# Reordering VectorE's two instruction streams in the six lead steps of a two-layer kernel

**Trace summary.** One profiled execution on the slowest core, in us unless ns is written; L12 is line 12 of the kernel. 1 busy time (PEld: TensorE's weight loads), 2 busy tenths in 40 slices (PEclk: granted clock), 3 DMA queues, 4 the chain that ended last, 5 costly groups with the idle time before them and its releaser, 6 DMA issues. The chain is left out here.

```text
span 4304.9 us, 93044 instructions
## 1 busy us (share of the span) xinstructions
PE 3666.5 (85%) x35913; PEld 2508.3 (58%) x35913; DVE 2836.9 (66%) x6271; ACT 2061.5 (48%) x4689; POOL 1055.2 (25%) x1502
## 2 busy tenths in 40 slices
PE   3989889798998979889798897979889798898976
PEld 1556566565655656566565555656556565555644
DVE  4657666676766667666676766767666676666654
ACT  1545545354553545545354453545545355454522
POOL 4050501405032050411405032050411405023010
PEclk8999989899998989989899998989989899998986
DMA  2000000000000000000000000000000000000000
GB/s 60 6 6 2 1 9 2 9 2 6 4 1 9 2 9 2 1 9 2 9 2 3 7 1 9 2 9 2 1 9 2 9 2 1 10 1 6 2 3 3
DMA packets 32340, 25.27 MB, mean 6 GB/s; under 512 B 4368, under 2 KB 30544, under 8 KB 31856
## 3 DMA queue, kind: packets, MB, share of 16 engines
q1 hardware_dynamic: 31856, 18.72, 1.5%
HBM read 14.52 MB, written 4.19 MB: 4 GB/s over the span
## 5 line engine op out<-in xcount | busy, mean ns | idle before, releaser
L535 ACT ACTIVATE ATT<-PS,NMX 128x512 f32<-128x512 f32 x1024 | 693.6, 683 | 692.8 <-DVE NMX L755 692.1
L755 DVE TENSOR_REDUCE NMX<-PS 128x1 f32<-128x512 f32 x1024 | 653.8, 680 | 365.6 <-PE PS L991 365.1
L991 PE MATMUL PS<-QKT 64*128 64x512 f32 x2048 | 625.0, 691 | 160.7 <-issue 83.3
L998 PEld LDWEIGHTS PS<-ID,ATT 128*128 128x128 f32 x4096 | 458.2, 145 | 502.7 <-issue 474.5
L998 PE MATMUL PS<-ID,ATT 128*128 128x128 f32 x4096 | 597.7, 288 | 78.0 <-ACT CXT L523 72.9
L469 POOL COPY GSIL<-REC 128x512 f32<-128x512 f32 x128 | 78.4, 612 | 2268.6 <-DVE REC L752 2268.6
L1012 PE MATMUL PS<-ATT,VE 128*64 128x128 f32 x8192 | 572.6, 283 | 15.0 <-DVE CXT L747 15.0
L1012 PEld LDWEIGHTS PS<-ATT,VE 128*64 128x64 f32 x8192 | 454.9, 141 | 86.1 <-issue 77.9
L615 ACT ACTIVATE WATT<-WATT 128x512 f32<-128x512 f32 x256 | 161.5, 631 | 535.6 <-DVE WATT L861 384.4
L763 DVE COPY ATT<-PS 128x512 f32<-128x512 f32 x512 | 350.0, 684 | 51.6 <-PE PS L998 49.9
L991 PEld LDWEIGHTS PS<-QKT 64*128 64x128 f32 x2048 | 172.3, 200 | 279.2 <-issue 183.0
(11 more groups left out here) (196 smaller groups left out, 6272.3 us busy)
## 6 DMA issues: line engine op xcount, KB each, us to landing
X<-in_x SPq DMA_DIRECT2D x32, 256.0 KB, 2.9
out<-X1B SPq DMA_DIRECT2D x16, 256.0 KB, 2.2
WQKV<-in_wqkv SPq DMA_DIRECT2D x1, 768.0 KB, 4.8
WG<-in_wg_t SPq DMA_DIRECT2D x1, 576.0 KB, 6.5
WU<-in_wu_t SPq DMA_DIRECT2D x1, 576.0 KB, 7.4
WD<-in_wd_t SPq DMA_DIRECT2D x1, 576.0 KB, 7.8
WO<-in_wo_t SPq DMA_DIRECT2D x1, 512.0 KB, 5.2
W<-in_w SPq DMA_DIRECT2D x2, 256.0 KB, 4.0
```

Source lines behind the costliest of these rows:

```text
L535: act.activation(PR[:, u % NP, :], PS[:, plan.bank("scores", u), :], ACT.Exp, bias=NMX[:, u:u + 1], accum_out=SUM[:, u:u + 1]).then_inc(s. ...
L755: dv.tensor_reduce(NMX[:, u:u + 1], PS[:, plan.bank("scores", u), :], AX.X, ALU.max, negate=True).then_inc(s.neg_max, 1)
L991: pe.matmul(PS[:, banks[half], :], QKT[rows, g, j % 2, t * P:(t + 1) * P], QKT[rows, g, 2, :], start=True, stop=True).then_inc(s.s_psum, 1)
L998: last = pe.transpose(PS[:, bank, k * P:(k + 1) * P], PR[:, v % NP, k * P:(k + 1) * P], ID[:, :])
```

**Timings so far.**

| | before |
|---|---|
| median time | 4299.52 us |
| profiled execution's own time | 4306.93 us |
| its span | 4304.9 us |
| TensorE (PE) matmul busy | 3666.5 us, 85% |
| TensorE weight load (PEld) busy | 2508.3 us, 58% |
| VectorE (DVE) busy | 2836.9 us, 66% |
| ScalarE (ACT) busy | 2061.5 us, 48% |
| GpSimd (POOL) busy | 1055.2 us, 25% |
| mean granted TensorE clock | 0.929 of full |

**Reference program.**

```python
x = L0_attn_inputs                                   # (16, 512, 128)
xn = _layernorm(x)
s = _L0_attn_ref(xn, ...)      # 16 query heads, 4 key/value heads, DH 64, RMS norm, rope, full softmax over 512 keys
g = _silu(_L0_ffn_ref(xn, ...))  # mixture of 16 experts, 4 of them per token, and a shared one
x = x + s * g
xn = _layernorm(x)
s = _L1_attn_ref(xn, ...)      # layernorm again, 16 heads of 8, softmax in windows of 64, then gelu MLP
g = _silu(_L1_ffn_ref(xn, ...))  # three linear layers with blockwise FP4 quantise/dequantise
x = x + s * g
```

**Modification.**

`both` gets an argument `lead`. In the first `lead` steps the portion of `layer1` that came ahead of `layer0`'s first part comes after it, right before the second portion of `layer1`. Only VectorE's call passes it, with `LEAD // 2` = 6; the other engines' streams stay as they were. No instruction is added, removed or resized.

```diff
-        def both(layer0, layer1):
+        def both(layer0, layer1, lead=0):
             n = 0
             while layer0 is not None or layer1 is not None:
-                if n < STEPS and layer1 is not None and next(layer1, OVER) == OVER:
+                later = n < lead
+                if not later and n < STEPS and layer1 is not None and next(layer1, OVER) == OVER:
                     layer1 = None
                 if layer0 is not None:
                     said = next(layer0, OVER)
                     if said == OVER:
                         layer0 = None
+                if later and layer1 is not None and next(layer1, OVER) == OVER:
+                    layer1 = None
                 if layer1 is not None and n < STEPS and next(layer1, OVER) == OVER:
                     layer1 = None
                 if layer0 is not None and said == MID:
                     next(layer0)
...
-                    both(layer0() if b0 is not None or nxt is not None else None, layer1() if b1_ is not None else None)
+                    both(layer0() if b0 is not None or nxt is not None else None, layer1() if b1_ is not None else None,
+                         LEAD // 2)
```

**Outcome.** The edit cost 2.4% of the run time.

The changed kernel takes 4399.91 us (median, 4394.65 to 4404.91), the kernel before 4296.65 us beside it (4289.5 to 4303.23; the three executions of above and one more): 103.3 us more, ratio 1.0241, 95% interval 1.0219 to 1.0262. The profiled execution has a span of 4402.9 us (before 4304.9), its mean granted clock is 0.927 (before 0.929).

What follows compares the result with a forecast made beforehand. TensorE, nearly back to back from step 3, was taken to be held by when VectorE lets it go on. Delays of 1.2 + 1.8 + 1.8 + 1.2 = 6.0 us a pass, 90 us over 15 passes, gave 4389 us, range 4345 to 4415.

Steps and rivals of the forecast that it cites:

- this wait: Steps 3 and 4, second layer: the query matmul needs the first QP copy, now later; TensorE waits 1.8 us in each step.
- The maxima gain nothing in steps 3 to 5: Step 3, VectorE: the maxima already waited 1.16 us for TensorE's scores, so moving them ahead gains nothing.
- The first steps: Steps 0 to 2: XL's normalisation stands behind a copy waiting for TensorE's transposes, so XL's transposes come 1.2 us later.
- 0.9 us won by earlier maxima: Step 1: maxima no longer behind a normalisation and statistics start about 1 us earlier; 0.9 us is taken off XL's delay.
- Step 5: Both value tiles are copied behind the maxima; the windowed scores wait for the second, some 1.2 us later.
- The sum: Whole pass: 1.2 + 1.8 + 1.8 + 1.2 = 6.0 us, over 15 passes with both layers 90 us.
- little to take it back: After the delays in a pass: a busy TensorE has little to recover them with, so the 90 us stay.

**Why the prediction was right, and where a step of it was not.**

**The main cause.** TensorE's second and fourth query matmul of the second layer (steps 3 and 4) have to wait until VectorE has copied the query tile before them out of the one PSUM bank that they share, and the new order puts this copy behind two maxima and a copy of the first layer. The prediction put this wait at 1.8 us, twice a pass. The trace shows 1.61 us of idle TensorE, 30 times, and starts that slip by 1.77 us each, 53 us over 15 passes. With the new order in steps 3 and 4 alone the kernel took 48.9 us more than before. With the new order everywhere and a second bank for the query tiles it took 65.2 us less than the changed kernel, and the second bank gave the kernel before nothing (ratio 1.0001, 0.9987 to 1.0016). So this wait is about half of the 103.3 us: 48.9 us where it stands alone, 65.2 us where it is taken out of the whole, of which 12 us are more than the 53 us that the wait itself comes to. The rest of the 103.3 us comes from the later and slower start in steps 0 to 2, the wait in step 5, and low clock later in the pass.

**The maxima gain nothing in steps 3 to 5.** Right: they waited for TensorE's scores before the change (1.16 us idle in step 3), so an earlier place in VectorE's queue only makes VectorE stand idle longer, 6.39 us in step 3.

**The first steps.** (Starts are counted from the end of the pass before, in the mean of 15 passes.) Predicted: 1.2 us a pass later (its own figures, 830.0 less 828.9, give 1.1), because XL, the second layer's normalised input, is made behind a copy that waits for TensorE's transposes, less 0.9 us won by earlier maxima. Measured: 1.36 us later at the scores of step 3, but only 0.41 us of it on this path, and this step failed. The maxima of step 2 came 1.36 us earlier rather than 0.9, XL was transposed only 0.57 us later, and the first query matmul started 0.41 us later. The other 0.95 us is clock: TensorE stood idle for 1.80 us ahead of XL, which it had not done before, and in 13 of 15 passes the first half of the first query matmul then took 1.22 us, where it took 0.70 us in every pass before; the mean granted clock around it was 0.66, the lower level (1.2 GHz) for most of the stretch. The low clock had been there before the change too (0.57), but on the transposes ahead. With six more transposes in that wait, whose output nobody reads, the kernel took 4366.66 us instead of 4399.91 us. The Trainium skill (TensorE: Matmul & The Clock Gate, section "HAM oscillation — how this bites in real kernels") describes a kernel in which TensorE's waits, there longer ones for a DMA, send it back to the lower clock for the work behind them. These traces agree in the direction, with 2.08 us for the query pair behind a wait of 1.80 us and 1.12 us where part of the wait was filled; yet in two of 15 passes the pair ran at full clock behind a wait as long.

**Step 5.** Predicted 1.2 us, because both value copies now stand in a row behind the maxima. Measured 1.09 us: TensorE's wait for them grew from 12.7 to 29.1 us in all. That both value copies stand ahead of the windowed scores is as predicted.

**The sum, and "little to take it back".** 6.0 us a pass predicted, 6.18 us measured, 92.7 us over 15 passes. The forecast of 4389 us was 11 us low. The closeness of 6.0 and 6.18 is in part chance: 12 of the 14 passes ahead of the last took 265.8 to 266.3 us where 13 took 259.0 to 259.5 before, which is about 6.8 us, and shorter passes bring the mean down. Of the 98.0 us between the two profiled spans 4.0 us lie ahead of any changed step.

That a busy TensorE takes nothing back held for the whole change, from 6.19 us at the windowed scores to 6.18 us at the end of the pass, but it is no rule, and here the argument was luck: with the new order in step 5 alone its 1.09 us a pass shrank to 2.9 us in the whole kernel, and with the new order in steps 0 to 4 the delay fell from 5.22 us at the windowed scores to 3.00 us at the end of the pass, 57.3 us in all. The delay is given back, or not, where the granted clock is low about 66 us into the pass: 0.54 for 7.4 us in the changed kernel, and 1.00 throughout in a pass of the kernel with the new order in steps 0 to 4, where 11 of 15 passes have no such stretch and the delay falls from 5.19 to 3.38 us between 55 and 70 us into the pass. The prediction didn't speak of the clock at all.

Still open is why the parts add up as they do: 66 us singly and 103 us together. The traces show that the difference arises at half-clock stretches, and that passes keep to a few lengths (some 259.4, 262.7 and 266.2 us); which waits bring a stretch on, and what holds the passes to these lengths, was not tried.

**What to carry to other kernels.**

Before moving an instruction ahead in one engine's queue, look at what ended its wait: if it waits for another engine anyway, the move gains nothing, and whatever it overtakes is late. What is overtaken is costly where it frees the only buffer that the busiest engine needs next, so look for the semaphore that lets that engine go on, and either keep the release early or give it a second buffer. And count not only the wait itself but the clock of the matmuls behind it.

**What the runs showed of the hardware that was not expected.**

- Behind a wait of 1.80 us on TensorE, early in the pass, the query and key matmuls ran at half clock (2.08 and 1.56 us a pair instead of 1.12 and 1.02 us), in 10 of the 12 passes with a wait of this length. Six extra transposes a pass, 0.82 us of work that nobody reads, made the kernel 33 us faster.
- Costs of separate waits didn't add. A wait of 1.09 us a pass cost 2.9 us in the whole kernel when it was the only one, and 46 us (4399.91 against 4354.26) on top of the others. In the traces the difference arises where a half-clock stretch is there or missing.
- Kernels that differ in nothing but the order of one queue had mean granted clocks from 0.927 to 0.937 in their profiled executions. Not all of that is the order: the kernel with the new order in steps 0 to 2 alone had 0.926 to 0.936 in its own ten executions.
- Passes keep to a few lengths. With the new order in steps 0 to 2 alone twelve passes had the scores of step 3 start alike, 22.8 to 23.2 us in, and yet six of them took 259.4 to 259.7 us, as before the change, and six 262.5 to 262.9 us.
